# Third quarter of each expert's W2 in two fp16 halves instead of float32, and the casts of the hidden blocks on ScalarE

**Trace summary.** The page is one execution under the profiler, slowest core; times in us unless marked ns, Lnnn a source line. Parts: engine busy times, 40 slices in busy tenths (PEclk is TensorE's granted clock), DMA queues, the critical chain, the costliest instruction groups (busy, mean ns, idle before and its releaser), DMA issues.

```text
span 805.9 us, 19427 instructions
## 1 busy us (share of the span) xinstructions
PE 761.7 (95%) x7709; PEld 512.0 (64%) x7724; DVE 556.1 (69%) x1246; ACT 393.2 (49%) x652; POOL 147.2 (18%) x381
## 2 busy tenths in 40 slices
PE   6979999999999999998869999999999999999994
PEld 4546566656666566655536777766677776667772
DVE  4466776666666776666769877757777977777780
ACT  3433334334433334335337766456766676676660
POOL 1254223223333223122010000010111111011110
PEclk9989999999999999999889999999999999999998
DMA  8999776666765666649049999959999999999920
GB/s 327 386 411 385 265 254 231 205 237 244 253 209 219 212 250 221 230 198 369 21 153 358 390 397 383 377 180 366 364 380 352 394 380 372 380 373 381 371 103 13
DMA packets 45910, 233.60 MB, mean 290 GB/s; under 512 B 9028, under 2 KB 9284, under 8 KB 21264
## 3 DMA queue, kind: packets, MB, share of 16 engines
q1 hardware_dynamic: 38848, 216.04, 71.7%
q0 software_dynamic: 5120, 13.16, 4.3%
q10 hardware_dynamic: 1872, 3.41, 1.1%
HBM read 219.44 MB, written 16.84 MB: 293 GB/s over the span
## 4 chain that ended last, share of the span: by engine, by line
PE 84%; DVE 5%; DMA 4%; ACT 3%; issue 2%; POOL 1%; another core or an unknown queue 0%; SPq 0%; DVEq 0%; POOLq 0%; ACTq 0%
PE out_fc_ps L855 14%; PE u_att_ps L628 8%; PE q_routing_ps L519 6%; PE scores_ps L549 6%; PE q_routing_ps L520 5%; PE q_routing_ps L521 5%; PE out_fc_ps L519 5%; PE out_fc_ps L521 5%; PE out_fc_ps L520 5%; PE k_self_scores_ps L521 4%; PE k_self_scores_ps L520 4%; PE k_self_scores_ps L519 4%; DMA x_for_first_norm<-x 3%; PE transposes_a_ps L528 3%; PE transposes_b_ps L528 2%
## 5 line engine op out<-in xcount | busy, mean ns | idle before, releaser
L1085 DVE SCALAR_TENSOR_TENSOR ions_then_split_chunks<-raw_weights,ions_then_split_chunks 128x2048 f16<-128x2048 f32 x64 | 145.2, 2285 | 56.5 <-ACT ions_then_split_chunks L977 54.3
L977 ACT ACTIVATE ions_then_split_chunks<-raw_weights 128x2048 f16<-128x2048 f32 x64 | 120.4, 1935 | 0.2 <-issue 0.2
L519 PE MATMUL q_routing_ps<-ctions_then_expert_tiles,ions_then_split_chunks 128*128 128x128 f16 x512 | 88.0, 220 | 0.4 <-DVE ctions_then_expert_tiles L1083 0.2
L520 PE MATMUL q_routing_ps<-ctions_then_expert_tiles,ions_then_split_chunks 128*128 128x128 f16 x512 | 88.0, 220 | 0.0
L521 PE MATMUL q_routing_ps<-ctions_then_expert_tiles,ions_then_split_chunks 128*128 128x128 f16 x512 | 87.9, 220 | 0.0
L1608 POOL DMA_INDIRECT out<-ctions_then_expert_tiles x16 | 28.5, 1784 | 275.8 <-DVE ctions_then_expert_tiles L1514 220.6
L1085 DVE SCALAR_TENSOR_TENSOR text_then_split_chunks<-ntext_then_raw_weights,text_then_split_chunks 128x2048 f16<-128x2048 f32 x32 | 72.8, 2287 | 7.1 <-ACT text_then_split_chunks L977 7.1
L1061 ACT ACTIVATE ctions_then_expert_tiles<-q_routing_ps,ctions_then_expert_tiles 128x128 f32<-128x128 f32 x128 | 37.2, 395 | 75.7 <-PE q_routing_ps L521 75.7
L1061 ACT ACTIVATE ctions_then_expert_tiles<-k_self_scores_ps,ctions_then_expert_tiles 128x128 f32<-128x128 f32 x128 | 36.7, 381 | 52.9 <-PE k_self_scores_ps L521 52.9
L977 ACT ACTIVATE text_then_split_chunks<-ntext_then_raw_weights 128x2048 f16<-128x2048 f32 x32 | 61.3, 1934 | 0.0
L855 PE MATMUL out_fc_ps<-ntext_then_raw_weights,ctions_then_expert_tiles 128*128 128x512 f32 x128 | 56.3, 592 | 0.0
(11 more groups left out here) (332 smaller groups left out, 2162.7 us busy)
## 6 DMA issues: line engine op xcount, KB each, us to landing
raw_weights<-w SPq DMA_DIRECT2D x64, 1024.0 KB, 7.4
ntext_then_raw_weights<-w SPq DMA_DIRECT2D x48, 1024.0 KB, 7.8
ntext_then_raw_weights<-ctx_tr SPq DMA_DIRECT2D x16, 1024.0 KB, 7.1
ntext_then_raw_weights<-ctx SPq DMA_DIRECT2D x16, 1024.0 KB, 8.6
text_then_split_chunks<-ctx_tr SPq DMA_DIRECT2D x16, 1024.0 KB, 7.1
text_then_split_chunks<-ctx SPq DMA_DIRECT2D x16, 1024.0 KB, 8.6
text_then_split_chunks<-w SPq DMA_DIRECT2D x16, 1024.0 KB, 10.3
x_to_add<-x SPq DMA_DIRECT2D x17, 256.0 KB, 2.7
```

The costliest lines, as they stand in the source:

```text
L519: pe.matmul(out_ps, left[0], right[0], start=first, stop=False)
L520: pe.matmul(out_ps, left[0], right[1], start=False, stop=False)
L977: act.activation(w_split[kk][:, 0], raw[kk], ACT.Copy, scale=WS).then_inc(w_hi[kk], 1)
L1085: dve.scalar_tensor_tensor(out=dst, in0=src, scalar=scale, in1=high, op0=ALU.mult, op1=ALU.subtract).then_inc(done, 1)
```

**Old kernel.**

| | before |
|---|---|
| median of 3 runs | 808.03 us |
| profiled execution | 808.04 us, span 805.9 us, granted clock 0.984 |
| TensorE matmul busy | 761.7 us (95%) |
| VectorE busy | 556.1 us (69%) |
| ScalarE busy | 393.2 us (49%) |
| GpSimd busy | 147.2 us (18%) |
| DMA moved | 233.60 MB, mean 290 GB/s |
| chain that ended last | PE 84%, DVE 5%, DMA 4%, ACT 3%, issue 2% |

**Computes.**

```python
xf = x.reshape(-1, 512)                       # 2048 tokens, after the attentions and a layer norm
score = softmax(xf @ Wg + bg); gate = max(score); idx = argmax(score)
# at most 128 tokens go to each of the 16 experts: buf is (16, 128, 512)
h = relu(einsum('ecd,edh->ech', buf, W1) + b1[:, None, :])     # W1: (16, 512, 2048)
y = einsum('ech,ehd->ecd', h, W2) + b2[:, None, :]             # W2: (16, 2048, 512)
out = x + y[idx, safe_pos] * gate[:, None]                     # tokens that were kept
```

**Patch.** The third quarter of W2 is split into fp16 halves like six chunks before it; only the last quarter stays float32. Its hidden block needs halves too: there are two buffers for hidden halves, so the third block's go into the first one's, once TensorE has used the first quarter of W2. The fp16 casts of the hidden blocks move from VectorE to ScalarE; VectorE keeps the subtractions. In the last tiles of the attention two semaphores become one, with counts one higher. VectorE's normalising of the next expert's rows also waits for the output of the expert before the current one.

```diff
--- before.py
+++ after.py
@@ -42,7 +42,7 @@
 
 ORDER = [(1, 0), (1, 1), (1, 2), (2, 0), (1, 3), (2, 1), (2, 2), (2, 3)]
 CHUNKS = len(ORDER)
-NATIVE = (6, 7)
+NATIVE = (7,)
 SPLIT = [kk for kk in range(CHUNKS) if kk not in NATIVE]
 
 
@@ -300,7 +300,6 @@
         wg_sum_copied = sem("wg_sum_copied")
         x_scaled = sem("last_x_scaled")
         k_half = sem("last_k_half")
-        k_half_cast = sem("last_k_half_cast")
         rope_last = sem("last_rope_steps")
         centred = sem("logits_centred")
         w_in = {kk: sem(f"w_chunk_loaded{kk}") for kk in SPLIT}
@@ -799,7 +798,7 @@
                 pe.matmul(of_ps[:, :], inner_parts[:], fc2_parts[:], start=True, stop=True).then_inc(fc2_done, 1)
                 keep_clock(next(rests), tr_b)
                 pe.wait_ge(roped, last + 1)
-                pe.wait_ge(k_cast, last + 1)
+                pe.wait_ge(k_cast, last + 2)
                 self_scores(k_ps)
                 keep_clock(next(rests), tr_b)
                 pe.wait_ge(x2_done, b + 1)
@@ -856,7 +855,7 @@
                                            stop=(hb == HB - 1 and c == C - 1))
                         mm.then_inc(w_used, 1)
                     else:
-                        pe.wait_ge(h_lo, 2 * e + hb + 1)
+                        pe.wait_ge(h_lo, 3 * e + hb + 1)
                         if hb == 0:
                             after(pe, y_out, e)
                             pe.wait_ge(e_sel, e + 1)
@@ -864,7 +863,7 @@
                                 pe.wait_ge(b2_lo, 1)
                             pe.matmul(y_ps[:, :], sel, b2_split, start=True, stop=False)
                         for c in range(C):
-                            mm = three(y_ps[:, :], both(hid_split[hb], cols(c)), both(w, c, A),
+                            mm = three(y_ps[:, :], both(hid_split[hb % 2], cols(c)), both(w, c, A),
                                        False, hb == HB - 1 and c == C - 1)
                         mm.then_inc(w_used, 1)
                     if kk == 5 and turn < E - 1:
@@ -1028,7 +1027,7 @@
                 exp_scores(b)
                 act.wait_ge(roped, b + 1)
                 hi(qk[:, 0, :], q_ps[:, :], q_done, last + 1, q_cast, scale=1.0 / WS)
-                hi(qk[:, 1, 0:half], k_ps[:, 0:half], k_half, 1, k_half_cast, scale=1.0 / WS)
+                hi(qk[:, 1, 0:half], k_ps[:, 0:half], k_half, 1, k_cast, scale=1.0 / WS)
                 relu_inner(b)
                 hi(qk[:, 1, half:D], ua_ps[:, half:D], k_done, last + 1, k_cast, scale=1.0 / WS)
                 exp_logits(a)
@@ -1046,13 +1045,18 @@
             def rows_hi(e):
                 hi(flat(e_t, 0), tr_a[:, :], e_tr, e + 1, e_hi)
 
+            def hid_hi(hb, e):
+
+                act.wait_ge(h_relu, 4 * e + hb + 1)
+                act.activation(hid_split[hb % 2][:, 0], hid[hb % 2], ACT.Copy).then_inc(h_hi, 1)
+
             def expert(e, k, p, turn):
                 for kk, (which, hb) in enumerate(ORDER):
                     if which == 1:
                         act.wait_ge(w_used, CHUNKS * e + kk + 1)
                         native = (2, hb) in [ORDER[n] for n in NATIVE]
-                        if native:
-                            after(act, h_lo, 2 * e + hb - 1)
+                        if hb != 1:
+                            after(act, h_lo, 3 * e + max(hb - 1, 0))
                         if hb == 0:
                             act.wait_ge(b1_loaded[p], 16 * (k + 1))
                         if native:
@@ -1063,6 +1067,11 @@
                                                bias=(b1_scaled if native else b1_e)[p][:, 4 * hb + hc:4 * hb + hc + 1],
                                                scale=1.0 if native else 1.0 / WS)
                         r.then_inc(h_relu, 1)
+                    if kk == 3:
+                        act.wait_ge(w_used, CHUNKS * e + kk + 1)
+                        hid_hi(2, e)
+                    elif which == 1 and hb < 2:
+                        hid_hi(hb, e)
                     if kk == 6 and turn < E - 1:
                         rows_hi(e + 1)
                     if chunk_to_split(e, kk, turn):
@@ -1427,11 +1436,11 @@
                 split_inner(b)
                 dve.wait_ge(rope_last, 3)
                 dve.tensor_tensor(qk_rot[:, 0], qk[:, 0], qk_rot[:, 0], ALU.add)
-                dve.wait_ge(k_half_cast, 1)
+                dve.wait_ge(k_cast, last + 1)
                 dve.tensor_tensor(qk_rot[:, 1, half:D], qk[:, 1, 0:half], sin[:, half:D], ALU.mult).then_inc(rope_last, 1)
                 dve.wait_ge(rope_last, 4)
                 dve.tensor_tensor(qk[:, 1, 0:half], qk[:, 1, 0:half], cos[:, 0:half], ALU.mult).then_inc(rope_last, 1)
-                dve.wait_ge(k_cast, last + 1)
+                dve.wait_ge(k_cast, last + 2)
                 dve.tensor_tensor(qk_rot[:, 1, 0:half], qk[:, 1, half:D], sin[:, 0:half], ALU.mult).then_inc(rope_last, 1)
                 dve.wait_ge(rope_last, 6)
                 dve.tensor_tensor(qk[:, 1, half:D], qk[:, 1, half:D], cos[:, half:D], ALU.mult).then_inc(rope_last, 1)
@@ -1482,6 +1491,7 @@
 
                 dve.wait_ge(e_loaded[p], 16 * (k + 1))
                 after(dve, e_tr, e)
+                after(dve, y_out, e - 1)
                 dve.tensor_scalar(e_hat, e_row[p][:, 0:D], e_row[p][:, D:D + 1], e_row[p][:, D + 1:D + 2],
                                   ALU.subtract, ALU.mult).then_inc(e_norm, 1)
                 dve.tensor_copy(e_x[p], e_row[p][:, 0:D])
@@ -1500,12 +1510,11 @@
             def expert(e, k, p, turn):
                 kn, pn = neighbour(k, p, 1)
                 for kk, (which, hb) in enumerate(ORDER):
+                    if kk in (0, 1, 3):
+                        hb = kk if kk < 2 else 2
+                        lo(hid_split[hb % 2][:, 1], hid[hb % 2], hid_split[hb % 2][:, 0], h_hi, 3 * e + hb + 1, h_lo)
                     if kk == 3 and turn < E - 1:
                         rows_hat(e + 1, kn, pn)
-                    if which == 1 and hb < 2:
-                        dve.wait_ge(h_relu, 4 * e + hb + 1)
-                        dve.tensor_copy(hid_split[hb][:, 0], hid[hb % 2]).then_inc(h_hi, 1)
-                        lo(hid_split[hb][:, 1], hid[hb % 2], hid_split[hb][:, 0], h_hi, 2 * e + hb + 1, h_lo)
                     if kk == CHUNKS - 1:
                         dve.wait_ge(w_used, CHUNKS * (e + 1))
                         dve.wait_ge(gate_done, e + 1)
@@ -1595,7 +1604,7 @@
                 store(last, x_ahead)
                 scatter_row(last, last // 2, 1, x_ahead_row[:, :])
                 pool.memset(newton[:, 0], 0.0).then_inc(last_issued, 1)
-                pool.wait_ge(k_cast, TILES)
+                pool.wait_ge(k_cast, TILES + 1)
                 pool.memset(b2_raw, 0.0).then_inc(b2_zero, 1)
                 pool.memset(e_index, 0.0).then_inc(e_idx, 1)
 
```

**After the run.** The edit hardly moved the run time (-0.45%).

The changed kernel takes 802.84 us (median of 20 runs, 798.46 to 804.63), the kernel before 806.75 us (20 runs, 802.41 to 811.41): a ratio of 0.9955, interval 0.994 to 0.997, about 3.9 us less. The forecast was 798 us, 10 us less.

What follows compares the result with a forecast made beforehand. TensorE was taken to set the pace in the expert stage: 808 - 13.5 (matmuls) + 1.5 (new waits) + 2 (first expert) = 798 us, 8 times in 10 between 792.5 and 806.

Steps and rivals of the forecast that it cites:

- The direction: Whole kernel: faster, 798 us against 808; chance of faster by over 0.5% put at 0.76.
- The saving of the matmuls: Expert stage, TensorE: a W2 quarter falls from 3.44 to about 2.6 us, 0.84 us per expert, 13.5 us in all.
- The step that failed: Expert rounds: work added to VectorE and ScalarE lies beside TensorE's path while it fits, about 19.8 and 19.1 of 22.6 us.
- new waits in the rounds: Expert rounds: VectorE delivers some steps only about a microsecond before TensorE asks, so 1.5 us allowed in total.
- The first expert's loss: Ahead of the first expert: one more weight subtraction before the first hidden block's, costing 2 us.
- The rival: Expert rounds: VectorE-ScalarE lockstep stays, round 24.0 us, kernel about 817 us; slower by over 0.5% had chance 0.11.
- Loads were no limit: Expert stage: bytes unchanged; shorter rounds want some 4% more than 379 GB/s, covered by loads running most of a round ahead.

**Why the prediction was wrong.**

The forecast was 798 us, 10 us less than before; measured is 802.84 against 806.75 us, 3.9 us less (ratio 0.9955, interval 0.994 to 0.997). The direction was right, the size was not. The main cause: TensorE now waits for VectorE, which works off its steps in a fixed order, in turns with ScalarE, and comes too late to the few that TensorE needs next. Added work stands ahead of these steps: in every round the hidden blocks' casts on ScalarE and a third hidden block on VectorE, and ahead of the first expert and in the rounds from the fifth expert on the added weight subtraction too. Of 13.5 us saved on TensorE, 9.8 are given back, in the profiled expert stage (375.77 us before, 372.12 after). In what follows a round is the time from one expert's last quarter of W2 to the next one's; there are 16 experts.

- The saving of the matmuls, 0.84 us for each expert by twelve fp16 matmuls of 0.22 us against 3.44 us in float32, was right. The chain shows one float32 quarter (3.43 us) per expert in place of two (6.87 us), and where VectorE was no longer late a round took 22.58 us against 23.42 us.
- The step that failed: the prediction had the added work of VectorE and ScalarE fit beside TensorE, with 1.5 us in all for new waits in the rounds. They cost 7.9 us (4.9 and 3.0, below). It rested on busy time summed from 640 to 680 us, where four chunks are split ahead, and on VectorE delivering about a microsecond before TensorE asks. The first four experts split eight ahead, and there six weight subtractions stand before the second half of the next expert's rows, not five as later. The prediction has no term of its own for them.
- Between the first and the fifth expert the four rounds were 4.9 us longer than 23.42 us (23.77 in the first) less 0.84 us. TensorE waited 1.03 us at an expert's start for the second half of its rows. In the second of these rounds VectorE was done with them 1.67 us before TensorE's last float32 matmuls of the expert ended in the kernel before, and 0.93 us after in the changed one. Moving only this step ahead of one weight subtraction in VectorE's order, with all work kept, brought these rounds from 23.94 to 22.76 us and the expert stage from 372.12 to 367.37 us. The added weight subtraction has no part in it, as it stands behind the rows there: cut to 8 of 512 columns, it left these rounds at 23.94 us. The casts have: with them back on VectorE the rounds took 23.09 us. How the other 0.5 us above 22.58 divides between the third hidden block and the shorter round was not measured.
- From the fifth expert on, 3.0 us were lost, a third of a microsecond in most rounds: TensorE's transposes waited for the rows' normalising, which the change put behind the third hidden block. With it put ahead again the rounds were 22.58 us and this part of the stage 251.35 us, against 254.40 us. Two other edits, each alone, gave the same 251.35 us: the casts back on VectorE, and the added weight subtraction cut to 8 of 512 columns. So this wait needs all three to be as they are in the changed kernel.
- The first expert's loss was forecast as 2 us for one more subtraction in front: the wait was 1.92 us (in all the first expert took 1.9 us more than 21.10 us less 0.84 us), and it was gone when the subtraction was cut to 8 of 512 columns. This term was right.
- The rival, VectorE and ScalarE in a lockstep that stays as long when both get more work, named the right pair of engines and the wrong amount: it had rounds of 24.0 us throughout; the first four had nearly that, the others 22.9 us. About half of the idle time it counted on was slack that could be used: before its weight subtractions VectorE idled 60.3 us from 480 to 780 us in the kernel before and 31.1 us in the changed one. What was left stood between a relu and the weight casts of ScalarE behind it (1.11, 0.60 and 0.53 us in one later round), and ScalarE now casts hidden blocks in that stretch too. With the three casts of an expert back on VectorE (0.42 us each there, 0.63 us on ScalarE) the stage took 367.91 us, 4.2 us less, though VectorE then had more to do.
- Loads were no limit, as forecast. The changed kernel moved 381 GB/s in the window from 640 to 680 us, and the kernel with the normalising put ahead of the third hidden block, at 22.58 us a round, moved 392 GB/s there, with TensorE 40.00 us busy in 40.
- The Trainium skill, "PSUM — Partial Sum Buffer", section "Engine vs sequencer instructions", says that the queues of ScalarE, VectorE and GpSimd are strict FIFO. By that rule a step can be late on an engine that idles elsewhere, and the traces agree: VectorE was busy 35.70 us in 40 and idle 1.11, 0.60 and 0.53 us ahead of the step that TensorE waited for.

What stays open: one kernel with both changes of order was not run, so that their gains add up is not shown. By the granted clock, executions of one kernel spread: the changed kernel's ran from 798.46 us at a mean clock of 0.991 to 804.63 at 0.984, and five of the six above 803.9 us had 0.979 to 0.981, so a single execution settles no 4 us of the whole time. The kernel with the rows' second half earlier had a ratio of 0.9866 to 0.9936 to the kernel before, the one with the normalising ahead 0.988 to 0.994, and the changed kernel 0.994 to 0.997; intervals that lie so close decide little, and what is said of the two rests on the rounds in one trace of each.

**What to carry to other kernels.**

When work moves beside a saturated engine, lay out the helpers' fixed order for every regime of the kernel (first rounds, deep and shallow look-ahead) and find which of its steps the busy engine waits for; the share of busy time does not tell it. Put what the busy engine needs next ahead of what is needed a round later. And handing a small step to another engine can cost time, though it takes work off the first one, when it lengthens the stretch that the first engine follows.

**What the runs showed of the hardware that was not expected.**

A wait of TensorE was once followed by a stretch at half clock, and yet that stretch cost next to nothing. In the kernel with the normalising of the next expert's rows put ahead of the third hidden block, TensorE idled 2.04 us before the first expert's first W2 matmul, and behind it the granted clock fell from 2.4 to 1.2 GHz; windows of that kernel, busy time of PE, PEld, DVE, ACT, POOL, then PEclk, DMA share and GB/s:
```profile
430.00:432.00 2.00, 0.25 (x5) 0.07 (x2) 1.94 (x3) 2.00 (x2) 0.00 (x0) 1.00 0.94 307
432.00:434.00 2.00, 1.71 (x6) 0.69 (x7) 2.00 (x2) 1.74 (x6) 0.00 (x0) 0.70 1.08 422
434.00:436.00 2.00, 2.00 (x6) 0.66 (x5) 2.00 (x3) 1.22 (x1) 0.00 (x0) 0.50 0.96 406
```
In the changed kernel the wait at the same place was 1.92 us, and the clock stayed at 1.00 in the windows around it:
```profile
423.00:425.00 2.00, 0.55 (x10) 0.37 (x7) 1.94 (x3) 2.00 (x2) 0.00 (x0) 1.00 1.06 381
425.00:427.00 2.00, 1.53 (x8) 0.73 (x9) 2.00 (x2) 1.86 (x6) 0.00 (x0) 1.00 0.94 393
```
The 1.48 us by which the first expert was longer than in the changed kernel lie there: from its first W2 matmul to the float32 quarter it took 12.95 us (432.29 to 445.24), against 11.48 us (425.46 to 436.94), and at 1.2 GHz the matmuls of 512 columns came every 0.43 us, not every 0.22 us. VectorE was not held up by it: it had the second half of the next expert's rows done 15.82 us after that first W2 matmul (448.11 us), against 15.83 us in the changed kernel (441.29 us). There TensorE had ended the expert at 440.37 us and waited for them, here it ended at 448.67 us and did not. So the next round was 1.36 us shorter (22.57 against 23.93 us), and of the 1.48 us only 0.12 us were lost. It is one execution; whether the order of that kernel or chance brought the lower clock about is not settled. The first two microseconds of the stage differ by execution as well: TensorE had waited 7.0 us just before in all six kernels, and the granted clock there was 0.50 in three of the profiled executions and 0.69 to 0.77 in the other three.
